# Contracting the feature products over 13 rows instead of 128 zero-padded ones in a recurrent two-tower kernel

### What does this kernel compute?

```python
def _tower(x, w_in, b_in, blocks):
    h = _leaky(x @ w_in + b_in)
    for w1, b1, w2, b2 in blocks:
        h = _leaky(_leaky(h @ w1 + b1) @ w2 + b2 + h)
    return h

def step(prev_delta, xk):
    fk, k = xk
    d = jnp.where(k == 0, fk[:, DELTA_IDX], prev_delta)
    fk = fk.at[:, DELTA_IDX].set(d)
    fe = _tower(fk[:, :N_FLAT], fw_in, fb_in, flat_blocks)
    pe = _tower(fk[:, N_FLAT:], pw_in, pb_in, path_blocks)
    h = _leaky(jnp.concatenate([fe, pe], axis=-1) @ cw1 + cb1)
    delta = jax.nn.sigmoid(h @ cw2 + cb2)[:, 0]
    return (delta, delta)
...
_, deltas = jax.lax.scan(step, zeros, xs)      # 128 steps, batch 512
```

### Which lines change?

The slices of `in_w` and `x_all` that enter the products on features become 13 partitions high, so these products (and one at the start that transposes the weights) contract over 13 rows. The zeroing of rows 13 and up of both buffers, its semaphores and the waits on them go; the zeroing of the row block into which a weight row is loaded stays.

```diff
--- before.py
+++ after.py
@@ -113,7 +113,7 @@
         hidden_w = sb("hidden_w", [HID, len(HIDDEN) * HID])
         weight = {n: hidden_w[:, i * HID:(i + 1) * HID] for i, n in enumerate(HIDDEN)}
         in_w = sb("in_w", [128, len(INPUTS) * HID])
-        weight.update({n: in_w[:, i * HID:(i + 1) * HID] for i, n in enumerate(INPUTS)})
+        weight.update({n: in_w[0:X_ROWS, i * HID:(i + 1) * HID] for i, n in enumerate(INPUTS)})
         x_w_T = sb("x_w_T_sb", [HID, IN_ROWS])
         columns_sb = sb("columns_sb", [HID, len(COLUMNS)])
         column = {n: columns_sb[:, i:i + 1] for i, n in enumerate(COLUMNS)}
@@ -135,7 +135,7 @@
             weight[n] = sized_w[:, i * HID:(i + 1) * HID]
         warm = sb("warm", [HID, HID], bf16)
 
-        x_all = sb("x_all", [128, ALL_X])
+        x_all = sb("x_all", [IN_ROWS, ALL_X])
         sigma = sb("sigma", [HID, 2 * ROWS])
         delta = sb("delta", [1, STEPS * ROWS])
 
@@ -161,13 +161,13 @@
             return tile[:, k % RING * ROWS:(k % RING + steps) * ROWS]
 
         def x_of(k, steps=1):
-            return x_all[:, k * ROWS:(k + steps) * ROWS]
-
-        (s_warm, s_in_zeros, s_x_zeros, s_inputs, s_delta_row, s_x, s_x_more, s_x_rest, s_columns, s_kept, s_stored) = (
-            sem(n) for n in ("s_warm", "s_in_zeros", "s_x_zeros", "s_inputs", "s_delta_row", "s_x", "s_x_more", "s_x_rest",
+
+            return x_all[0:X_ROWS, k * ROWS:(k + steps) * ROWS]
+
+        (s_warm, s_inputs, s_delta_row, s_x, s_x_more, s_x_rest, s_columns, s_kept, s_stored) = (
+            sem(n) for n in ("s_warm", "s_inputs", "s_delta_row", "s_x", "s_x_more", "s_x_rest",
                              "s_columns", "s_kept", "s_stored"))
-        s_ones, s_identity, s_inputs_zeros, s_row_zeros = (
-            sem(n) for n in ("s_ones", "s_identity", "s_inputs_zeros", "s_row_zeros"))
+        s_ones, s_identity, s_row_zeros = (sem(n) for n in ("s_ones", "s_identity", "s_row_zeros"))
         s_loaded = [sem(f"s_loaded{i}") for i in range(len(LOADS))]
         loaded = {n: s for names, s in zip(LOADS, s_loaded) for n in names}
         s_delta_w, s_zeros_T, s_signed, s_sized, s_diagonal, s_spread, s_spread_a, s_x_w_T = (
@@ -229,7 +229,6 @@
             sp.dma_start(x_all[0:IN_ROWS, FIRST_STEPS * ROWS:FIRST_X], dram["x"][:, FIRST_STEPS * ROWS:FIRST_X])\
               .then_inc(s_x_more, 16)
 
-            sp.wait_ge(s_x_zeros, 1)
             here, done, parts = FIRST_X // ROWS, 0, 0
             for part, after in X_PARTS.items():
                 for past in [past for past in STORED_AT if done < past <= after]:
@@ -255,9 +254,6 @@
             pool.wait_ge(s_warm, 1)
             pool.memset(in_w[0:32, 2 * HID:3 * HID], 0.0).then_inc(s_row_zeros, 1)
             pool.wait_ge(s_row_zeros, 1)
-            for n, (first, past) in enumerate(((32, 64), (64, 128))):
-                pool.memset(in_w[first:past, 0:3 * HID], 0.0).then_inc(s_inputs_zeros, 1)
-                pool.wait_ge(s_inputs_zeros, n + 1)
             pool.memset(ones[:, :], 1.0).then_inc(s_ones, 1)
             pool.wait_ge(s_ones, 1)
             pool.affine_select(identity[:, :], ones[:, :], [[-1, HID]], ALU.is_equal, 0.0, base=0,
@@ -278,8 +274,6 @@
             pool.tensor_scalar(sign_diagonal[:, :], identity[:, :], sign[:, :], None, ALU.mult).then_inc(s_diagonal, 1)
             pool.wait_ge(s_delta_w, DELTA_COLUMNS)
             spread_column("bias_out")
-            pool.memset(in_w[:, 3 * HID:], 0.0).then_inc(s_inputs_zeros, 1)
-            pool.memset(x_all[:, FIRST_X:], 0.0).then_inc(s_x_zeros, 1)
 
         @block.scalar
         def _(act):
@@ -377,9 +371,6 @@
 
         @block.vector
         def _(dve):
-            for first, past in ((32, 64), (64, 128)):
-                dve.memset(x_all[first:past, 0:FIRST_X], 0.0).then_inc(s_in_zeros, 1)
-
             def path_layer(what):
                 layer, first, steps = what
                 n = number[what]
@@ -396,7 +387,6 @@
                        .then_inc(s_read, 1)
                     return
                 if layer == "x_1a":
-                    dve.wait_ge(s_inputs_zeros, 3)
                     dve.tensor_copy(in_w[0:IN_ROWS, 3 * HID:], ps_path[n % PATH_BANKS][0:IN_ROWS, 0:HID])\
                        .then_inc(s_read, 1)
                     return
@@ -512,7 +502,7 @@
 
             def make_x_w_T(products):
                 pe.wait_ge(s_identity, 1)
-                return product(products[:, 0:IN_ROWS], "x", identity[:, 0:IN_ROWS])
+                return product(products[:, 0:IN_ROWS], "x", identity[0:X_ROWS, 0:IN_ROWS])
 
             def make_x_1a(products):
                 pe.wait_ge(s_x_w_T, 1)
@@ -599,8 +589,7 @@
 
             pe.wait_ge(s_inputs, 16)
             pe.wait_ge(s_x, 16)
-            pe.wait_ge(s_in_zeros, 2)
-            pe.wait_ge(s_inputs_zeros, 2)
+            pe.wait_ge(s_row_zeros, 1)
             product(first_path[0][0], "in", x_of(0)).then_inc(s_path0_mm, 1)
             path_layer(("in", 1, 3))
             product(first_flat[0][0], "x", x_of(0))
```

### What does the profiler show before the change?

The page is one execution under the profiler, slowest core; times in us unless marked ns, Lnnn a source line. Parts: engine busy times, 40 slices in busy tenths (PEclk is TensorE's granted clock), DMA queues, the critical chain, the costliest instruction groups (busy, mean ns, idle before and its releaser), DMA issues.

```text
span 505.9 us, 31431 instructions; the slowest of 8 cores (504.4 to 505.9 us)
## 1 busy us (share of the span) xinstructions
PE 501.3 (99%) x13836; PEld 476.8 (94%) x13836; DVE 340.2 (67%) x1417; ACT 333.1 (66%) x1732; POOL 12.0 (2%) x19
## 2 busy tenths in 40 slices
PE   8999999999999999999999999999999999999997
PEld 6999999999999999999999999999999999999997
DVE  5766667767667666677676676666666766766662
ACT  3666666666666666666666666666666666666665
POOL 8100000000000000000000000000000000000000
PEclk9999999999999999999999999999999999999999
DMA  2000000000000000000000000000000000000000
GB/s 61 12 4 3 5 4 10 5 3 4 5 5 4 10 5 4 5 5 3 4 5 11 4 3 5 4 4 5 9 4 6 4 4 4 4 4 5 5 3 3
DMA packets 1311, 3.19 MB, mean 6 GB/s; under 512 B 356, under 2 KB 1093, under 8 KB 1173
## 3 DMA queue, kind: packets, MB, share of 16 engines
q1 hardware_dynamic: 1030, 1.19, 0.9%
q10 hardware_dynamic: 146, 0.01, 0.0%
HBM read 1.16 MB, written 0.03 MB: 2 GB/s over the span
## 4 chain that ended last, share of the span: by engine, by line
PE 98%; DMA 1%; ACT 0%; issue 0%; SPq 0%; DVE 0%; ACTq 0%
PE ps_path L493 19%; PE ps_1a L493 17%; PE ps_2b L493 15%; PE ps_head L493 13%; PE ps_2a L493 13%; PE ps_1b L493 12%; PE ps_out L493 10%; DMA hidden_w<-hidden 1%; ACT res L293 0%; SPq L226 0%; SPq L225 0%; PE ps_path L521 0%; DVE in_w L400 0%; PE ps_path L522 0%; ACT l_head L293 0%
## 5 line engine op out<-in xcount | busy, mean ns | idle before, releaser
L437 DVE TENSOR_TENSOR most_in<-sigma,minus_ring 128x32 f32<-128x32 f32 x254 | 48.9, 193 | 108.4 <-ACT sigma L325 108.4
L293 ACT ACTIVATE l_1a<-ps_1a 128x32 f32<-128x32 f32 (+1 forms) x255 | 50.3, 197 | 46.2 <-PE ps_1a L493 40.2
L493 PE MATMUL ps_1b<-l_1a,hidden_w 128*64 128x32 f32 (+1 forms) x1020 | 77.4, 231 | 0.0
L493 PE MATMUL ps_2a<-res,hidden_w 128*64 128x32 f32 (+1 forms) x1020 | 76.8, 230 | 0.2
L493 PE MATMUL ps_2b<-res,identity 128*64 128x32 f32 (+1 forms) x1020 | 73.5, 223 | 0.0
L493 PE MATMUL ps_out<-l_head,sized_w 128*64 128x32 f32 (+1 forms) x1020 | 72.8, 222 | 0.3 <-ACT l_head L293 0.3
L493 PE MATMUL ps_1a<-sigma,sized_w 128*64 128x32 f32 x1016 | 72.4, 221 | 0.0
L293 ACT ACTIVATE res<-ps_1b 128x32 f32<-128x32 f32 (+1 forms) x255 | 50.3, 197 | 33.5 <-PE ps_1b L493 23.4
L493 PE MATMUL ps_1a<-most_in,sized_w 128*64 128x32 f32 x1016 | 72.2, 221 | 0.0
L493 PE MATMUL ps_head<-res,hidden_w 128*64 128x32 f32 (+1 forms) x1020 | 70.7, 218 | 0.2
L442 DVE SCALAR_TENSOR_TENSOR f_in<-most_in,pos_size,rest_in 128x32 f32<-128x32 f32 x254 | 64.0, 252 | 9.0
(11 more groups left out here) (115 smaller groups left out, 1197.8 us busy)
## 6 DMA issues: line engine op xcount, KB each, us to landing
hidden_w<-hidden SPq DMA_DIRECT2D x5, 128.0 KB, 3.6
x_all<-x SPq DMA_DIRECT2D x4, 78.0 KB
x_all<-x SPq DMA_DIRECT2D x2, 32.0 KB, 2.6
x_all<-x SPq DMA_DIRECT2D x1, 52.0 KB
out<-delta SPq DMA_DIRECT2D x3, 8.0 KB
in_w<-inputs SPq DMA_DIRECT2D x1, 32.0 KB, 1.6
x_all<-x SPq DMA_DIRECT2D x1, 26.0 KB
columns_sb<-columns ACTq DMA_DIRECT2D x1, 6.0 KB, 1.8
```

What stands on the lines that cost most here:

```text
L293: return act.activation(dst, src, ACT.Prelu, bias=0.0, scale=1.0, alpha=NEG)
L437: dve.tensor_tensor(half(most_in, which), of, half(ring(minus_ring, k), which), ALU.max)\
L493: last = pe.matmul(dst[at:at + TILE, :], w[:, at:at + TILE], src, start=start, stop=True, skip_group_check=True)
```

### How long did it take before?

| what | value |
|---|---|
| median of 3 runs | 507.6 us (507.49 to 508.72) |
| the profiled execution's own time | 507.62 us |
| its span on the slowest core | 505.9 us (all cores 504.4 to 505.9) |
| granted TensorE clock | 0.999 of full speed |
| TensorE (PE) busy | 501.3 us, 99% |
| weight loads (PEld) busy | 476.8 us, 94% |
| VectorE / ScalarE busy | 340.2 us, 67% / 333.1 us, 66% |
| GpSimd busy | 12.0 us, 2% |

### What did the forecast say?

The prediction took TensorE to bound the kernel, its chain of waits being 98% its own matmuls. It summed 507.6 - 0.2 (start) + 40 (changes of shape in the loop) = 548 us, with a range of 507 to 580 us.

### What happened to the run time?

The kernel now needs 13.1% more time.

The changed kernel takes 574.62 us (median; 571.75 to 577.15), the kernel before in the same comparison 508.16 us. The ratio is 1.1305, with a 95% interval of 1.123 to 1.1379: slower by 66.5 us, or 13%. Two of the four runs of the changed kernel took about 572 us, 64 us more than before; in the other two, at 577 us, one or two cores had a span of about 575.4 us where the rest had 566.9 to 570.4 us.

What follows compares the result with a forecast made beforehand.

Steps and rivals of the forecast that it cites:

- a cost per change of shape: In the loop: each change in or out of a 13-row product delays TensorE, 504 changes at 0.08 us, 40 us.
- the only change of tile shape that it saw: Before the change, the first 128*32 product starts 0.26 us after the last 128*64, about 0.14 us later than the rhythm.
- the other way that it named: In the loop: a change of rows alone needs no emptying, only the start moves, 507.3 us; chance within 0.3% 0.20.
- an estimate of 0.08 us: In the loop: delay per change, lowered from 0.14 us for earlier refill and delay falling into existing waits.
- the forecast delay in the loop: In the loop: 252 products with a change in and a change out, 504 x 0.08 = 40 us.
- The unreduced 0.14 us: In the loop: 504 changes at the full 0.14 us each would be 71 us.
- 0.2 us of gain: At the start: zeroing and waits go, but the chain runs through the hidden weights' load, so only 0.2 us saved.

### Why was the prediction right, and what it missed?

**The main cause.** Each time TensorE went from a product over all 128 rows to one over 13 rows, or back, the next product started about 0.124 us late: it, and its weight load, no longer overlapped the one before. The 0.124 us come from the loop, where two steps with eight such changes grew from 7.72 to 8.71 us. The loop has 252 products on features (x_1a in every step, `in` and `x` in every second), each alone between products over 128 rows, so 504 changes; 504 x 0.124 = 63 us of the 66.5 us. With the contraction cut to 13 rows and all zeroing left in place the kernel took 571.81 us against 507.47 us, as long as the whole change (574.62 us, with runs from 571.75 to 577.15).

**Right: TensorE bounds the loop, and a cost per change of shape outweighs all else.** The prediction took the only change of tile shape that it saw in the trace of before, 0.14 us between weights of 128*64 and 128*32, as the price of a change of rows. (Its two distances, 0.26 and 0.11 us, give 0.15.) That a change of rows would cost what one of columns does was an assumption. The starts around products on features bear it out at 0.10 to 0.15 us a change, and they refute the other way that it named, that only columns count and nothing moves but the start. The range, 507 to 580 us, held both ways, so the starts say more for the mechanism than the time does. The Trainium skill, "TensorEngine Tiling (Array Packing)", Key Properties, says that changing the tiling mode drains TensorE; the trace agrees, with weight loads 0.24 and 0.26 us apart across a change where they had been 0.11 and 0.12.

**Too small: the size of a change.** The prediction lowered the read 0.14 us to an estimate of 0.08 us, for an earlier refill of the array and for delays hidden in waits that were there already. Neither showed: the loop's step grew from 3.86 to 4.355 us, 0.124 us a change. So the forecast delay in the loop was 40 us and the real one 63 us. The four changes around one x_1a and one `in` add 0.10, 0.11, 0.15 and 0.12 us, 0.48 us together, as much as a step of four changes grew (0.495 us), so next to none of the delay was hidden. The unreduced 0.14 us (71 us) was nearer.

**Too broad: what counts as another shape.** The prediction spoke of a product with another number of rows than its neighbours. With 96 rows the kernel took 507.72 us against 507.47, and no product started late; with 64 rows it took 571.2 us against 506.79, as with 13. So another number of rows alone costs nothing; the cost sets in somewhere between 96 and 64 rows and is the same at 64 and at 13, as it would be if what counts is whether the product falls into a smaller tile height than its neighbours. The Trainium skill, "TensorEngine Tiling (Array Packing)", Available Configurations, lists tile heights of 128, 64 and 32 rows; the runs agree, in that 96 rows behaved as 128 and both 64 and 13 did not.

**Excluded: the product over few rows is slow in itself.** A product of 64 columns over 13 rows was followed by another over 13 rows after 0.16 us, against 0.14 us for the same pair over 128 rows; when the order was changed so that as many products made 122 changes fewer, about 14 us came back once the 9.8 us that the new order costs over 128 rows are taken off, and the loop's steps in the traces give the same 14 us. Nor did the weight load shrink with the rows: its mean went only from 138 to 130 ns for x_1a. The Trainium skill, "TensorE: Matmul & The Clock Gate", section LDWEIGHTS, says that a weight load takes time by its columns and not by its rows; the trace agrees but for these 8 ns.

**Wrong: the start.** The prediction gave 0.2 us of gain for the zeroing and its waits. The first x_1a came 2.5 us later instead (medians of the cores, 10.36 and 12.89 us). It came as late where the zeroing had been kept and only the rows were cut (11.62 to 13.29 us, against 10.15 to 11.74 before), so the zeroing had cost nothing that shows, and the late start goes with the cut rows. The medians of the cores were 10.3 to 11.2 us in the three kernels with products over 128 or 96 rows, and 12.0 to 12.9 us in the four with 13 or 64. Some of it is the changes of height there, but most goes with a slow rhythm of TensorE at the start that lasted longer (below). On two cores where it ended at like times (last slow product at 8.28 us with 13 rows, at 8.58 us with 96) the first x_1a started at 11.67 and 11.30 us, so the changes alone come to about half a us, an estimate from these two cores. Why the rhythm lasted longer was not tested.

### What carries over to other kernels?

Padding a short contraction with zero rows to the height of its neighbours cost nothing that shows here, on a TensorE busy with full-height products, and cutting the padding out of tidiness did: every isolated product over 64 or 13 rows cost about 0.25 us, while one over 96 rows cost nothing. If short products are wanted for another reason, put them side by side, but price the new order by itself first. And where the modelled ends of matmuls hide gaps, compare starts: the idle column showed nothing of the 63 us.

### What did the hardware show that was not expected?

At the start, products of 64 columns begin 0.21 us apart, later 0.12 us. Before, the slow rhythm ended at about 6.6 us on core 4 and after 9 us on core 0; after the change, at about 8.5 us on core 0 and past 13 us on core 4. The last slow product started by 9.5 us on all 24 cores of the three kernels with products over 128 or 96 rows, and not before 7.7 us on any of the 32 cores of the four with 13 or 64. In the run with 13 rows and the zeroing kept, core 4 held it to 27 us, and had a span of 575.4 us where the other cores had 567.8 to 569.6. TensorE's timeline of that core, first 32-column products of the slow rhythm, then of the fast one:

```profile
25.49 0.41 PE L493 MATMUL ps_2b<-res,identity 128*64 128x32 f32 x4
25.70 0.41 PE L493 MATMUL ps_1b<-f_in,identity 128*64 128x32 f32 x4
...
30.78 0.29 PE L493 MATMUL ps_2b<-res,identity 128*64 128x32 f32 x4
30.89 0.29 PE L493 MATMUL ps_1b<-f_in,identity 128*64 128x32 f32 x4
```

0.21 us from one to the next became 0.11 us, half. The profile's granted clock reads 1.00 through all of this stretch, so its rows do not show a change of level, and why the rhythm changes when it does was not tested. The core that held it longest was the one that set that run's time; it fits the distance between 572 and 577 us among the runs of the changed kernel, of which no trace of the longer ones exists.
